# Two-phase attention and ternary FFN, 4096 rows per core: layer norm and transposes of phase one moved ahead and onto DMA, maxima folded in the last score stage, phase two with more buffers

## What was changed

- Layer norm of chunk c+1 is done at the start of stage c (DVE, before the scores of c), and ln1T has two buffers. Chunks 0 and 1 are projected in units of two strips, interleaved, at the start.
- Of the 64 packs of phase one, 12 stay on TensorE (the layer-norm output of strips 0 to 7, f of strips 28 to 31); 52 are DMA transposes on SyncE's queue.
- The stores of the scores move from SyncE's queue to GpSimd's; loads in phase two stay on ScalarE's queue.
- The absolute sum, the scale and the ternary weights are made in stages 2 to 6, written to HBM and loaded in one transfer after the last projection.
- All column maxima are folded in the last stage (transposes of up to four strips into one PSUM bank, one reduction), between its score groups. In the last stage strips 31 and 30 go first, then 29 and 28 alternate by chunk; the loads, exponentials and transposes of the first strips of phase two start within it.
- Phase two still goes from strip 31 to 0; PSUM banks of the product, p, out1, outb and ln2T get two or three buffers, and the second product of a strip runs between the halves of the product two strips later.
- The host passes the projection weights and the bias in the layout in which they are loaded.

```diff
@@ -26,46 +26,80 @@
...
+UNITS = [[0, 1], [2, 3], [4, 5], [6, 7]]
+UNITS += [list(range(4 * c, 4 * c + 4)) for c in range(2, NCH)]
+UNITS_OF = [[0, 1], [2, 3]] + [[c + 2] for c in range(2, NCH)]
...
 def score_groups(c):
...
+
+    if c < NCH - 1:
+        return [(I, cc) for I in range(4 * c, 4 * c + 4) for cc in range(c + 1)]
+    return ([(I, cc) for I in (31, 30) for cc in range(NCH)]
+            + [(I, cc) for cc in range(NCH) for I in (29, 28)])
...
-TSEQ += [p[1:] for c in range(NCH) for p in PACKS[c]]
-TSEQ += [("o", 0)]
-TIDX = {t: i for i, t in enumerate(TSEQ)}
+
...
+ABS_AT = {2: spread([0, 1, 2, 3], 2), 3: spread([4, 5, 6, 7], 3)}
+SCALE_AT = score_groups(4)[1]
+Q_AT = {4: spread([0, 1, 2], 4), 5: spread([3, 4, 5], 5), 6: spread([6, 7], 6)}
...
         def gpsimd_program(eng):
...
+                I, cc = g
+                i = SIDX[g]
+                if has_band(I, cc):
+                    eng.wait_ge(v_diag, DIAG_NO[g])
+                else:
+                    eng.wait_ge(a_er, i + 1)
+                eng.dma_start(
+                    es_d[I * P:(I + 1) * P, cc * 512:cc * 512 + width(I, cc)],
+                    er_dst(g)).then_inc(d_er[i % NER], 16)
+
...
             def ln_apply(s):
                 k = s % 2
                 eng.wait_ge(a_rs, s + 1)
-                if s >= 2:
-                    eng.wait_ge(p_tr, TIDX[("x", s - 2)] + 1)
-                eng.tensor_scalar(lnb[k][:, :], xbuf(s)[:, :],
+                if 3 <= s < 11:
+                    eng.wait_ge(p_tr, TNO[("x", s - 3)])
+                elif s >= 11:
...
+            def neg_max(a, b):
+
+                eng.reduce_max(negm[:, a:b], rm3[:, a:b, :], AXX,
...
+            def fold(k, a, b):
+
+                eng.wait_ge(p_fold, k)
+                eng.reduce_max(rm3[:, a:b, 8],
+                               MC[:, 0:(b - a) * P].rearrange(
+                                   "p (i x) -> p i x", x=P),
+                               AXX).then_inc(v_fold, 1)
+                eng.wait_ge(v_fold, k)
+                neg_max(a, b)
...
             def quant(c):
-                i = 2 * (c % 2)
-                dst = wqT[:, c * D:(c + 1) * D]
-                eng.wait_ge(d_q[c % 2], 16 * (c // 2 + 1))
+                eng.wait_ge(d_ft, 16 * (NH + c + 1))
                 if c == 0:
-                    eng.wait_ge(p_er, N_SC)
-                    eng.wait_ge(p_tr, ALL_T)
+                    scale_out()
                     eng.wait_ge(v_scale, 3)
-                eng.tensor_scalar(dst, xb[i][:, :], col(NHTH), None,
+                else:
+                    eng.wait_ge(d_qs, 16 * c)
+                eng.tensor_scalar(qst[:, :], fst[:, :], col(NHTH), None,
                                   ALU.is_lt).then_inc(v_lt, 1)
                 eng.wait_ge(v_lt, c + 1)
...
+            def load(t):
+
+                I = ORD[t]
+                k = t % 3
...
-                eng.wait_ge(a_row, nth(I + 3))
-                eng.wait_ge(a_col, nth(I + 3))
-                if I == 27:
-                    eng.wait_ge(d_keep[1], 16 * nq(30))
-                    wait_strip_stored(eng, 27)
-                    wait_strip_stored(eng, 28)
+                if t >= 3:
+                    eng.wait_ge(a_row, t - 2)
+                    if t >= 4:
+                        eng.wait_ge(a_col, t - 3)
+                if t == 0:
+                    eng.wait_ge(p_fT, len(PSEQ))
+                    upto = SIDX[(31, 7)]
+                elif t == 1:
+                    upto = SIDX[(30, 7)]
+                else:
+                    upto = N_SC - 1
+                if t <= 3:
+                    for i in range(upto - NER + 1, upto + 1):
+                        eng.wait_ge(d_er[i % NER], er_no(i))
+                if t == 1:
+                    eng.wait_ge(v_ap, NST)
...
+            def project(u, h):
+                i = PIDX[(u, h)]
+                bk = bank[4 + i % 2]
+                tiles = UNITS[u]
...
-                    eng.wait_ge(a_fT, n - 1)
+                if i >= 2:
+                    eng.wait_ge(a_fT, i - 1)
                 if h == 0:
-                    eng.wait_ge(a_te, TIDX[("x", 4 * c + 3)] + 1)
+                    if c < 2:
+                        eng.wait_ge(a_te, TNO[("x", tiles[-1])])
+                    else:
...
+            def fold(k, a, b, last):
+
+
+                if k == 1:
+                    eng.wait_ge(a_te, TNO[("f", 31)])
                 else:
-                    eng.wait_ge(v_cm, cm_no(LASTQ[28]))
-                eng.transpose(MC[:, 0:P], cmax[:, I * P:(I + 1) * P],
-                              idf[:, :]).then_inc(p_mc, 1)
-
-            def mfin_row(I):
-                eng.wait_ge(v_tmp, nth(I))
-                if I == NST - 2:
-                    eng.wait_ge(v_scale, 1)
+                    eng.wait_ge(v_fold, k - 1)
+                eng.wait_ge(v_cm, CM_NO[last])
+                for I in range(a, b):
+                    inst = eng.transpose(MC[:, (I - a) * P:(I - a + 1) * P],
+                                         cmax[:, I * P:(I + 1) * P], idf[:, :])
+                    if I == b - 1:
...
+            def lsum(t):
+                eng.wait_ge(g_sum, t)
+                if t == 1:
+                    eng.wait_ge(v_fold, 9)
+                else:
+                    eng.wait_ge(v_l, t - 1)
+                eng.matmul(MC[:, 0:2], acc[:, 0:P], col(ONE2, 2),
                            start=True, stop=True).then_inc(p_l, 1)
...
+            def second(t):
+                for nb in range(2):
+                    if nb == 0:
+                        if t == LAST:
+                            eng.wait_ge(a_te, len(TSEQ))
+                        else:
+                            eng.wait_ge(d_l2[t % 2], two_no(t))
+                    if t == 0:
+                        eng.wait_ge(d_wq, 16)
...
+            project(0, 3)
+            for h in range(4):
+                project(1, h)
+            for h in range(4, NH):
+                project(0, h)
+                project(1, h)
+            s0 = score_groups(0)
+            score(s0[0])
+            pack("x", 4)
+            score(s0[1])
+            pack("x", 5)
+            score(s0[2])
+            score(s0[3])
+            project(2, 0)
+            project(2, 1)
+            pack("x", 6)
+            project(2, 2)
+            project(2, 3)
+            pack("x", 7)
+            for h in range(4, NH):
+                project(2, h)
+            for c in range(1, NCH):
                 for h in range(NH):
-                    project(c, h)
-                for i, g in enumerate(score_groups(c)):
-                    score(*g)
+                    project(UNITS_OF[c][-1], h)
+                for g in score_groups(c):
...
+                            fold(1, 30, 31, (30, 7))
+                        if g[0] == 28 and g[1] >= 1:
+                            fold(g[1] + 1, 4 * g[1] - 4, 4 * g[1],
+                                 (28, g[1] - 1))
+                        if g == (28, 2):
+                            negm_rows(1)
+            fold(9, 28, 30, (29, 7))
+
+            for t in range(NST):
+                I = ORD[t]
                 order = list(range(I + 1, NST)) + list(range(0, I + 1))
-                if nn >= 0:
-                    mfin_col(nn)
-                for nb, pos in points(I):
-                    j = order[pos]
-                    if (nb, pos) == (0, 26) and I < LAST:
-                        lsum(I)
-                    if (nb, pos) == (0, 28) and nn >= 0:
-                        mfin_row(nn)
-                    if pos == 0:
-                        if I < LAST:
-                            eng.wait_ge(v_o1, half_no(I + 1, nb))
-                            eng.wait_ge(a_col, nth(I))
-                        else:
-                            eng.wait_ge(a_er, N_SC)
-                    if I == LAST and nb == 0:
-                        if pos % 8 == 0:
-                            eng.wait_ge(d_p31[pos // 8], 16)
-                        if j >= 28:
-                            eng.wait_ge(a_te, TIDX[("f", j)] + 1)
-                    elif j == 0 and I < LAST:
-                        eng.wait_ge(d_pt[I % 2], 16 * ((nth(I) + 1) // 2))
-                    inst = eng.matmul(
-                        bank[nb][:, :], pT[I % 2][:, j * P:(j + 1) * P],
-                        f_sb[:, j * D + nb * 512:j * D + (nb + 1) * 512],
-                        start=(pos == 0), stop=(pos == LAST))
-                    if pos == LAST:
-                        inst.then_inc(p_av, 1)
-                if I < LAST:
-                    second(eng, pv)
-            pack("o", 0)
-            second(eng, 0)
-
...
+            def ln1_trans(s):
+                c = s // 4
+                eng.wait_ge(v_ap, s + 1)
+                if s % 4 == 0:
+                    eng.wait_ge(p_fT, proj_no(c - 2))
+                eng.dma_start_transpose(
+                    ln1T[c % 2].rearrange("p (c x) -> p c x", c=NH)[
```

(110 more changed lines are left out.)

1162 lines of the change are left out of this document (521 added, 641 removed).

## What the kernel has to compute

```
def _L0_attn_ref(x, W, b):                      # x: (8, 4096, 1024) f32
    f = jnp.einsum('bsd,hd->bsh', x, W) + b
    e = jnp.einsum('bih,bjh->bij', f, f) + distance_bias(4096)[None]
    attn = jax.nn.softmax(e, axis=-1)           # bias: 0.01 * clip(|i-j|, 0, 10)
    return jnp.einsum('bij,bjh->bih', attn, f)
def _L0_ffn_ref(x, weight):
    scale = jnp.maximum(jnp.mean(jnp.abs(weight)), 1e-5)
    w_ternary = jnp.clip(jnp.round(weight / scale), -1.0, 1.0)
    return jnp.einsum('bsi,oi->bso', x, w_ternary * scale)

x = L0_attn_x
x = x + _L0_attn_ref(_layernorm(x), L0_attn_W, L0_attn_b)
x = x + _L0_ffn_ref(_layernorm(x), L0_ffn_weight)
```

## Where the time went without the edit

| | us |
|---|---|
| median of 3 runs | 1042.76 |
| lowest, highest | 1038.6, 1067.56 |
| profiled execution, its own time | 1040.03 |
| its span, slowest core (core 2) | 1038.5 |
| spans of the eight cores | 1012.2 to 1038.5 |

### Its profile

The page is one execution under the profiler, slowest core; times in us unless marked ns, Lnnn a source line. Parts: engine busy times, 40 slices in busy tenths (PEclk is TensorE's granted clock), DMA queues, the critical chain, the costliest instruction groups (busy, mean ns, idle before and its releaser), DMA issues.

```text
span 1038.5 us, 15770 instructions; the slowest of 8 cores (1012.2 to 1038.5 us)
## 1 busy us (share of the span) xinstructions
PE 977.1 (94%) x4864; PEld 475.7 (46%) x4958; DVE 527.5 (51%) x923; ACT 357.7 (34%) x519; POOL 158.3 (15%) x160
## 2 busy tenths in 40 slices
PE   7799999999999989577999999999999999999996
PEld 6355554545454434233444444444444444444442
DVE  5455765757585455154234344445455555555532
ACT  3466555545444634111211323222222222232300
POOL 4000000000000000000001011131324243444530
PEclk9899999999999988776889999999999999999997
DMA  8533443525134663986679898988888797979320
GB/s 235 182 102 122 148 147 121 178 102 179 71 140 155 218 183 123 262 231 182 168 211 252 211 258 208 267 196 231 226 215 231 200 233 181 228 173 230 75 83 40
DMA packets 214897, 186.90 MB, mean 180 GB/s; under 512 B 106656, under 2 KB 181664, under 8 KB 212896
## 3 DMA queue, kind: packets, MB, share of 16 engines
q1 hardware_dynamic: 147584, 127.17, 45.3%
q10 hardware_dynamic: 67200, 58.72, 19.6%
q0 software_dynamic: 32, 0.00, 0.0%
HBM read 109.06 MB, written 51.38 MB: 154 GB/s over the span
## 4 chain that ended last, share of the span: by engine, by line
PE 82%; SPq 7%; DMA 5%; issue 3%; DVE 2%; ACT 1%; DVEq 0%; ACTq 0%
PE pb L912 37%; PE pb L826 21%; PE pb L935 11%; PE pb L810 9%; SPq L991 4%; DMA xb<-ft 3%; PE pt L796 2%; SPq L1046 2%; DMA ln2T<-ln 1%; DMA xe<-x 1%; DVE wqT L466 0%; PE pb L857 0%; PE pb L851 0%; DVE outb L576 0%; PE pt L797 0%
## 5 line engine op out<-in xcount | busy, mean ns | idle before, releaser
L912 PE MATMUL pb<-f,pTa 128*128 128x512 bf16 x1002 | 233.3, 388 | 16.3 <-DVE o L551 14.9
L826 PE MATMUL pb<-fT 128*128 128x512 bf16 (+3 forms) x1123 | 241.8, 369 | 2.1 <-ACT fT L643 0.5
L912 PE MATMUL pb<-f,pTb 128*128 128x512 bf16 x1003 | 234.2, 390 | 1.3
L826 PEld LDWEIGHTS pb<-fT 128*128 128x128 bf16 x1152 | 110.6, 100 | 116.3 <-issue 18.6
L912 PEld LDWEIGHTS pb<-f,pTa 128*128 128x128 bf16 x1024 | 102.2, 101 | 133.2 <-issue 34.3
L912 PEld LDWEIGHTS pb<-f,pTb 128*128 128x128 bf16 x1024 | 102.3, 101 | 119.4 <-issue 27.1
L684 ACT ACTIVATE p<-eB,negm 128x3968 bf16<-128x3968 f32 (+30 forms) x31 | 62.0, 2002 | 212.9 <-DMA pTb<-p 108.6
L935 PE MATMUL pb<-wqT,ln2T 128*128 128x512 bf16 x502 | 122.3, 396 | 12.6 <-DVE wqT L466 7.9
L551 DVE SCALAR_TENSOR_TENSOR o<-pb,st,xres 128x512 f32<-128x512 f32 x64 | 48.0, 750 | 156.4 <-PE pb L912 156.4
L810 PE MATMUL pb<-ln1T,WT 128*128 128x512 bf16 x500 | 114.6, 387 | 7.8 <-ACT fT L643 5.7
L659 ACT COPY er<-pb 128x512 f32<-128x512 f32 (+2 forms) x128 | 68.9, 550 | 94.0 <-PE pb L826 66.6
(11 more groups left out here) (84 smaller groups left out, 597.4 us busy)
## 6 DMA issues: line engine op xcount, KB each, us to landing
escr<-er SPq DMA_DIRECT2D x105, 256.0 KB, 2.1
xres<-x SPq DMA_DIRECT2D x32, 512.0 KB, 4.7
out<-outb SPq DMA_DIRECT2D x32, 512.0 KB, 6.7
xb<-x SPq DMA_DIRECT2D x28, 512.0 KB, 3.7
xb<-ft SPq DMA_DIRECT2D x16, 512.0 KB, 6.3
wst<-wt SPq DMA_DIRECT2D x8, 512.0 KB, 9.1
escr<-eB SPq DMA_DIRECT2D x15, 256.0 KB, 3.6
eB<-escr ACTq DMA_DIRECT2D x2, 1792.0 KB, 11.1
```

The source lines that it names most:

```text
L826: inst = eng.matmul(bk[:, 0:n], fT[:, h * S + I * P:h * S + (I + 1) * P], fT[:, h * S + c0:h * S + c0 + n], start=(h == 0), stop=(h == NH ...
L912: inst = eng.matmul(bank[nb][:, :], pT[I % 2][:, j * P:(j + 1) * P], f_sb[:, j * D + nb * 512:j * D + (nb + 1) * 512], start=(pos == 0), s ...
```

## Forecast, written ahead of the run

TensorE was taken to bound the kernel almost everywhere; savings of 27 (packs) + 15 (start) + 18 (idle time) + 22 (clock) + 3 (double banks) = 85 us gave 1042.8 - 85 = 958 us, between 930 and 1005 us.

## On the chip

Change in run time: +2.8%.

The changed kernel takes 1065.75 us (median of 4 runs, 1063.6 to 1067.19) against 1040.68 us for the kernel before: 1.0275 times as long, with a 95% interval of 1.0182 to 1.0368. It is slower, and whether by more than 2% the interval leaves open. Its profiled execution took 1067.19 us; the slowest core (core 1) spans 1065.5 us, and the eight cores lie between 1008.3 and 1065.5 us, where those of the kernel before lay between 1012.2 and 1038.5 us. The mean core went from 1025 to 1039 us.

The account below looks back on a forecast made before the run.

Parts of the forecast that it names:

- the idle time at the phase boundary: At 400 to 500 us, TensorE idles 25 us, mostly for the ternary weights' load and late score loads; 18 us saved.
- the lowered clock behind it: Around the phase boundary, TensorE runs at clocks of 0.71 and 0.75, then 0.86; 22 us saved.
- double banks: In phase two, double banks save 3 us.
- the 52 groups of transposes (packs): In phase one, 52 packs at 0.46 + 0.07 us each leave TensorE, saving about 27 us.
- the step that the DMA engines have room for the transposes: In phase one, DMA engines at a share of 0.35 can take the transposes, each 4.8 us from issue to landing.
- The rival that the prediction named: Score stores take 7 us or more on GpSimd's queue, 144 score groups 0.8 us more each; near 1070 us; slower: 0.04.
- The start: At the kernel's start, weights in load order and projection after two strips save 15 us.
- worried about VectorE: In the last stage, folds are added to VectorE, already 64% busy in phase one; no us given.

## Looking back

### Why the prediction was wrong

The prediction was 958 us, 85 us faster; the change made the kernel 25 us slower (1040.68 to 1065.75 us). The main cause is that in phase two a large load is issued right behind a large transpose by DMA; the second is that the 52 transposes moved to DMA cost more than they save. A third part was never priced.

**The main cause: in phase two each transpose of p and a score load are issued together, and both crawl.** Phase two transposes the exponentials p of each strip by DMA and loads the scores of later strips. In the changed kernel SyncE issues the transpose of the next strip and ScalarE a score load at the same event, the end of a strip's product. The two are about 1 MB and 2 MB. Of 80 early transposes with a load issued within 2 us behind them, 26 took over 14 us to land and the longest 39.5 us; in the kernel before, where a load is issued only ahead of a transpose, none of 96 took more than 13.7 us. On the slowest core TensorE stood idle for two of them, for 23.3 and 21.2 us, and for 49 of the first 170 us of phase two in all. Issuing each load one strip later left the kernel at 1060.73 to 1070.38 us. Issued one strip later and also held back until the transpose has landed, the loads let phase two go from 581 to 636 us by core to 569 to 576 us, and the kernel from 1065.75 to 1014.17 us (the kernel before took 1040.68 us in the same series as the 1065.75, and 1036.15 us in that of the 1014.17). It also explains the spread: between the first product and 625 us a core met two to six landings of over 14 us, and the metric takes the slowest. What decides whether such a pair goes in 10 us or in 40 stays open: later in phase two such transposes landed in about 8 to 12 us. Shown is that holding the load back removes nearly all of the slow cases (30 of 96 over 14 us, 26 of them with a load within 2 us behind, became 2 of 96). The Trainium skill, page "DMA: Bandwidth & Descriptors", section "Issuing engines are not separate DMA queues", says that DMAs issued by different engines run on the same 16 DMA engines and interleave; by that page two queues buy no separation, and the trace agrees: with a load on ScalarE's queue behind it a transpose on SyncE's landed in up to 39.5 us, with no load in flight in 6.6 us.

**The step that failed first: the idle time at the phase boundary (18 us), the lowered clock behind it (22 us) and double banks (3 us), booked as 43 us of gain.** The prediction took the idle time of the kernel before, named its releasers (a 13.39 us load for the ternary weights, late loads of scores), saw that the change moves them away, and booked the gap as gain. It didn't ask what the next releaser would be. The new schedule has three loads of 2 MB issued at once there, and a transpose with the next load 0.3 us behind it soon after. From the first product to the end the mean core took 615 us before and 606 us after: 9 us of gain, and none on the slowest core (625 and 626 us).

With the collision taken out it is 571 us, 44 us less than before. That this meets the 43 us is luck, for two of the three terms were mis-sized and the errors cancel. In the first 170 us of phase two TensorE was idle 28.5 us before (mean of the cores) and 0.3 us with the loads held back, more than the 18 us booked. The 22 us of clock were read from a core that was granted 0.81 from 377 to 433, 450 to 467 and 478 to 538 us, which by its busy time cost it 17 us in those 170 us. Only one other core had that. The other six had such a gap without it, and what they lost there at the lower level of 1.2 GHz was 4 to 5 us each. So most of the clock term was not a consequence of the gap and was not the change's to win.

**The second cause: the 52 groups of transposes (packs) that leave TensorE for the DMA engines were booked as 27 us of gain.** The price of a pack on TensorE, 0.46 + 0.07 us, stands in the trace of the kernel before, but it is one side of the balance. The DMA transposes raise the DMA share in phase one: between 200 and 300 us it was 0.35 before, 0.82 after, and 0.48 with the packs on TensorE again and the other changes kept. Stores of 256 KB landed in 2.1 us before, 3.9 us after, 2.8 us with the packs back. The ring of four score buffers then stops ScalarE's evictions (us waited in total, times, longest). Before, between 53 and 414 us:

```profile
ACT er L659 <- DMA escr<-er: 2.3, 2, 1.2
```

After, between 50 and 440 us:

```profile
ACT er L684 <- DMA escr<-er: 50.5, 28, 5.5
```

Both are from the slowest core; over the cores the wait is at most 5.5 us before and 31 to 60 us after (both between 50 and 440 us), and 7 to 31 us with the packs on TensorE and the loads held back. Phase one runs in eight stages, 0 to 7, each the projection and the scores of one chunk. With the loads of phase two held back in both, stages 1 to 6, mean of the cores, took 15.6 us longer with the transposes on DMA than with them on TensorE (307.9 against 292.3 us), and the whole kernel 12 us longer (1014.17 against 1002.23 us). So the term has the opposite sign: +12 to +16 us where -27 us was booked, a miss of some 40 us. What failed is the step that the DMA engines have room for the transposes at a share of 0.35: a share is a mean, and a store must land within four groups of scores, whatever the mean.

**The lowered clock of phase one cost little or nothing of its own.** Two kernels with the same DMA work in phase one show it, the changed kernel and the one with the loads of phase two held back. Between 100 and 200 us the slowest core of the first executed 366 matmuls at a granted clock of 0.79, busy 92.38 of 100 us; that of the second 370 at 0.93, busy 81.27 us:

```profile
100.00:200.00 100.00, 81.27 (x370) 36.20 (x369) 53.30 (x102) 39.70 (x79) 15.57 (x29) 0.93 0.84 213
```

Over stages 1 to 6, mean of the cores, TensorE was idle 26.5 us and lost 22.8 us of its busy time to a lowered clock in the first kernel, 36.3 and 13.3 us in the second: 49.3 and 49.6 us together. The faster clock only turned busy time into idle time. By the cores some 2 us can be the clock's: cores 0 to 3 of the changed kernel, the only ones at 0.81, took 309.9 us for stages 1 to 6 against 302.4 us on cores 4 to 7, and in the other kernel, with no core at 0.81, it was 310.5 against 305.3 us.

**The rival that the prediction named had the right place and the wrong cause.** It said that the stores in GpSimd's queue behind transposes would take 7 us or more, and the ring of four would set the pace. The stores took 3.9 us, and the ring did stop ScalarE. That the 1070 us of this rival lie near the measured 1065.75 us is luck: it put the whole loss on the score groups, and 34 us of it are phase two's (43 booked, 9 gained). But with the stores of stages 0 to 6 on SyncE's queue they took 3.8 us and stages 1 to 6 306.8 instead of 306.3 us: beside the transposes the queue makes no difference, and the transposes do. With the packs on TensorE, SyncE's queue was 7 us the slower one (298.5 against 291.4 us).

**The start came near its forecast:** 15 us were booked for weights in load order and projection after two strips; stage 0 ended at 39 us instead of 52, 12 us earlier by the unrounded times. How the two divide it was not tried.

**Not priced at all: the rest of phase one, and the last stage.** The prediction worried about VectorE and put no term down for it. With the packs on TensorE and the loads held back, stages 1 to 6 still take 292.3 us against 277.5 us before, 15 us more. TensorE is idle in them for 10.8 us against 1.6 us (mean of the cores); 6.2 us of that end with ScalarE's eviction of a projection (fT) and 2.8 us with VectorE's partial sum of the absolute weights. There the layer norm of the next chunk stands in a block at the head of a stage, and the ternary work, which was in phase two, is in VectorE's queue between the scores. At the end of stage 4 of that kernel the chain runs over VectorE (start us, us, what), from the column maximum over the layer norm statistics to ScalarE's eviction of fT:

```profile
213.76 0.55 DVE cmax L445
214.30 0.60 DVE st L380
214.91 0.60 DVE st L381
...
216.62 0.68 ACT fT L681
```

and VectorE is busy 9.62 of 10 us around it:

```profile
207.00:217.00 10.00, 9.90 (x52) 4.56 (x50) 9.62 (x17) 4.64 (x9) 2.16 (x4) 1.00 0.63 217
```

TensorE itself is busy 9.90 us of those 10, so this place shows VectorE full, and not what it costs. This is a reading of the trace; no run separated the layer norm's place from the ternary work, nor from the stores' 0.7 us more (2.8 against 2.1 us), and how the 15 us divide stays open. The last stage took 5 to 7 us more than before in every variant (82.9 to 84.5 against 77.7 us), with waits of 8.46 and 11.47 us for stores while loads and the first transposes of phase two run beside them. Which of the folds, the loads and the exponentials costs it was not tried.

The account for the mean core, which went from 1025 to 1039 us: the start gave 12 us, stages 1 to 6 cost 29 us (14 for the transposes by DMA, 15 not priced), the last stage and the step to the first product about 7 us, and phase two gave 9 us instead of 43. The slowest core went from 1038.5 to 1065.5 us in the profiled executions, 27 us, as it gained nothing in phase two.

### What to carry to other kernels

When a change removes the wait that ends a gap, price the gap by the wait that comes second, and list what will be in flight there: an idle stretch of 30 us is worth nothing until the transfers behind it have been moved too. Two large transfers released by the same event are worth trying in order, with a wait on the first one's landing. Here that took the kernel from 1065.75 to 1014.17 us, some 47 us when the 4.5 us between the two times of the kernel before are taken off, and TensorE was idle for at most 0.8 us in the first 170 us of phase two on any core. Moving work to DMA engines that look 35% busy is to be priced by the landing time of the transfers that the scarcest buffers beside them wait for, not by the share, and the quickest test is to look at that landing after the move. A lowered clock in a row is to be checked on the other cores before it is booked as the price of a gap.

### What the runs showed of the hardware

- A large transfer issued behind a large transpose by DMA, on another queue, can hold it up for a long time. A transpose of about 1 MB with a load of about 2 MB issued within 2 us behind it landed in 8.0 to 39.5 us, a third of them (26 of 80) in over 14 us. With loads issued only ahead of it and still in flight it landed in 6.5 to 13.7 us in the kernel before (88 cases) and in up to 17.2 us with the loads held back (87 cases). In the changed kernel 4 of 15 such cases took over 14 us too, three of them beside loads that had been in flight for 22 us or more. With the loads held back and no load in flight it landed in 5.4 to 6.2 us (9 cases).
- The queue that issues a 256 KB store made no difference beside the transposes: 3.9 us to landing from GpSimd's queue, 3.8 us from SyncE's.
- The granted clock takes a third value, 0.81, between the two levels of 1.2 and 2.4 GHz, on some cores of a die and not on others. In the kernel before, cores 2 and 3 had it from 377 us on in stretches up to 538 us while cores 0 and 1 had 1.00 between their gaps; all eight cores had been busy at 1.00 from 39 to 364 us. In the changed kernel cores 0 to 3 had it, cores 0 and 1 from 71 us and cores 2 and 3 from 116 us, until 232 and 277 us, and cores 4 to 7 never. It didn't decide when phase one ended (first products at 427 to 441 us on cores 0 to 3, at 425 to 436 us on cores 4 to 7). What sets it was not tried.
